# Experts stage: operand pairs of 16-bit floats in place of pairs of rounded 32-bit floats

## The chip, the cores and the metric

The kernel runs on one core of one Trainium2 chip. The metric is device time in microseconds, from launch to end. Three runs of the kernel before took 2695.33, 2695.63 and 2698.02 us, median 2695.63. One further execution was profiled: 2697.68 us, with a span of 2696.0 us between its first and last instruction.

## The reference, cut to what matters

Four layers follow each other over a batch of 16 sequences of 256 tokens with 256 features: a gated recurrence, a mixture of experts, a scan with a short convolution, and two transformer layers with windowed attention. The change lies in the second, which takes the recurrence's output, 4096 tokens, and sends each to two of eight experts with room for 1075 rows each:

```python
buf = jnp.zeros((E, C + 1, D), xf.dtype).at[e_ord, pos].add(x_disp)[:, :C]
h = jax.nn.gelu(jnp.einsum('ecd,edh->ech', buf, W1) + b1[:, None, :], approximate=False)
y = jnp.einsum('ech,ehd->ecd', h, W2) + b2[:, None, :]
```

with D = 256, a hidden width of 1024 and E = 8. All inputs are 32-bit floats. The results are weighted, summed per token and added to the input.

## The kernel before, in words

The stages are separate blocks of one program, with a barrier between them: `gated_recurrence` (256 steps), `route` (which writes the rows into their expert's slots in DRAM), `experts` (line 451), `combine_and_scan`, and `transformer`. In `experts` every product of two 32-bit matrices is made of three matmuls. Each operand is split into `hi`, the value rounded to the matmul's own reduced 32-bit format (`F32R`), and `lo`, the rest in the same format; the products are hi by hi, hi by lo and lo by hi, in the order of `HALVES` (line 488), all summed in the same PSUM bank. The recurrence does the same with pairs of 16-bit floats, with weights scaled by 256.

The work is cut into 24 chunks of 360 slot rows, three per expert (`CPE`), six per pass of the loop (`CB`), since the weights' buffers alternate between two experts. The first pass and the last are written out, the two between them are a loop on each engine. Each engine has its own program, and they meet in semaphores:

- SP (line 491) loads both weight matrices of an expert (1 MB each) as soon as the split of the ones before has read the raw tiles, and the rows of a chunk (360 KB) into one of three buffers `rin`.
- PE (line 530) goes per chunk through `up` (line 539: 8 groups of 6 matmuls, stationary a 128 x 128 tile of W1, moving the 360 columns of `xin`, one PSUM bank of three per group), `turn` (line 531: six transposes of the next chunk's rows into `p_t`), and `down` of the chunk before (line 554: 3 groups of 24 matmuls, stationary 120 columns of `hid`, moving the 256 columns of W2). `up` waits at its start for the split rows and, once per expert, for the split W1, and in each group for the gelu three groups back. `down` waits for the split gelu rows, and in each group for the bias addition of the chunk before.
- ACT (line 586) applies gelu with its bias to each group's bank (line 602), into one of three `gelu` tiles, and waits for the group's sum and for the split of the gelu three groups back.
- DVE (line 606) makes all splits. Per chunk: `split_hidden` (line 624, eight pairs of a cast L629 and a subtraction L631), `take` (line 609, L612 and L614, the next chunk's rows out of PSUM), in four of six chunks `weights_split` (line 616, L620 and L622, one weight matrix of the next expert), and `bias` (line 633, L638, three additions out of PSUM for the chunk before).
- POOL (line 664) stores the finished rows, one transfer per chunk.

The order of the work on each engine is that of the program text; nothing is planned by costs.

Of the kernel before, what the change touches and what calls it, by code (L numbers as in the profile page):

```python
# [8 lines left out]
F32 = mybir.dt.float32  # L9
F16 = mybir.dt.float16  # L10
F32R = mybir.dt.float32r
# [5 lines left out]
D = 256  # L17
T = B * L
P = 128
KD = D // P  # L20
# [291 lines left out]
HID = 1024  # L312
KH = HID // P
CAP = int(round(TOP * T * 1.05 / E))
CHUNK = 360
SUB = CHUNK // 3
CPE = -(-CAP // CHUNK)
# [133 lines left out]
def experts(nc, ctx, mem, A):  # L451
# [6 lines left out]
    sb = lambda n, s, d=F32: ctx.enter_context(nc.sbuf_tensor(n, s, d))  # L458
# [1 line left out]
    sem = lambda n: ctx.enter_context(nc.semaphore(n))  # L460
    ident, slots, ydram = mem["ident"], mem["slots"], mem["ydram"]
    w1_raw, w2_raw = sb("w1_raw", [P, KD, HID]), sb("w2_raw", [P, KH, D])
    w1 = [[sb(f"w1_{h}{q}", [P, KD, HID], F32R) for h in ("hi", "lo")] for q in range(2)]
    w2 = [[sb(f"w2_{h}{q}", [P, KH, D], F32R) for h in ("hi", "lo")] for q in range(2)]
    b1 = [sb(f"b1_{q}", [P, KH]) for q in range(2)]
    b2 = [sb(f"b2_{q}", [P, D]) for q in range(2)]
    rin = [sb(f"rin{q}", [SUB, 3, D]) for q in range(3)]
    xin = [[sb(f"xin_{h}{q}", [P, KD, CHUNK], F32R) for h in ("hi", "lo")] for q in range(2)]
    gelu = [sb(f"gelu{q}", [P, CHUNK]) for q in range(3)]
    hid = [[sb(f"hid_{h}{q}", [P, KH, CHUNK], F32R) for h in ("hi", "lo")] for q in range(2)]  # L470
    yout = [sb(f"yout{q}", [SUB, 3, D]) for q in range(2)]
    p_t = pb("p_t", [P, KD, 512])
    p_h = [pb(f"p_h{q}", [P, CHUNK]) for q in range(3)]
    p_y = [pb(f"p_y{q}", [SUB, D]) for q in range(3)]
    w_in, b_in, w_hi, w_split = [sem("w1_in"), sem("w2_in")], [sem(f"b_in{q}") for q in range(2)], sem("w_hi"), sem("w_split")
# [10 lines left out]
    sv = slots.rearrange("(a s p) d -> a p s d", p=SUB, s=3)  # L486
    yv = ydram.rearrange("(a s p) d -> a p s d", p=SUB, s=3)
    HALVES = ((0, 0), (0, 1), (1, 0))

    @blk.sync  # L490
    def _(sp):
# [93 lines left out]
    @blk.scalar  # L585
    def _(act):
        for timed, dram, _ in orders:
            for tt in range(TT):

                act.dma_start(dram.rearrange("(m t) b k h -> t b m (k h)", t=TT)[tt],  # L590
                              timed[tt * B:(tt + 1) * B, :, :, :].rearrange("b m k h -> b m (k h)")).then_inc(order_written, 16)
        act.sem_inc(gelu_ready, 3)
        act.sem_inc(h_ready, 3)
        with act.Fori(0, NI) as i:
            for c in range(CB):
                if c % CPE == 0:
                    act.wait_ge(b_in[c // CPE], 32 * i + 32)
                for j in range(KH):
                    u = c * KH + j
                    act.wait_ge(h_sum, KH * CB * i + u + 1)  # L600
                    act.wait_ge(h_ready, KH * CB * i + u + 1)
                    nc.scalar.activation(gelu[u % 3][:, :], p_h[u % 3][:, :], ACT.Gelu,  # L602
                                         bias=b1[c // CPE][:, j:j + 1]).then_inc(gelu_ready, 1)

    @blk.vector
    def _(dve):
        dve.sem_inc(y_ready, 3 * CB)

        def take(i, c):
            hi, lo = xin[c % 2]  # L610
            dve.wait_ge(turned, CB * i + CB + c + 1)
            nc.vector.tensor_copy(hi[:, :, :], p_t[:, :, 0:CHUNK]).then_inc(xin_hi, 1)  # L612
            dve.wait_ge(xin_hi, CB * i + c + 1)
            nc.vector.tensor_tensor(lo[:, :, :], p_t[:, :, 0:CHUNK], hi[:, :, :].bitcast(F32), ALU.subtract).then_inc(xin_ready, 1)  # L614

        def weights_split(i, q, n):
            e = i * 2 + q
            raw, (hi, lo) = ((w1_raw, w1[q]), (w2_raw, w2[q]))[n]
            dve.wait_ge(w_in[n], 16 * e + 16)
            nc.vector.tensor_copy(hi[:, :, :], raw[:, :, :]).then_inc(w_hi, 1)  # L620
            dve.wait_ge(w_hi, 2 * e + n + 1)
            nc.vector.tensor_tensor(lo[:, :, :], raw[:, :, :], hi[:, :, :].bitcast(F32), ALU.subtract).then_inc(w_split, 1)  # L622

        def split_hidden(i, c):
            hi, lo = hid[c % 2]
            for j in range(KH):
                u = c * KH + j
                dve.wait_ge(gelu_ready, KH * CB * i + u + 4)
                nc.vector.tensor_copy(hi[:, j, :], gelu[u % 3][:, :]).then_inc(h_hi, 1)  # L629
                dve.wait_ge(h_hi, KH * CB * i + u + 1)  # L630
                nc.vector.tensor_tensor(lo[:, j, :], gelu[u % 3][:, :], hi[:, j, :].bitcast(F32), ALU.subtract).then_inc(h_ready, 1)  # L631

        def bias(i, c):
            if not (isinstance(i, int) and i == 0 and c < 2):
                dve.wait_ge(y_stored[c % 2], 16 * (CB // 2 * i + c // 2))
            for s in range(3):
                dve.wait_ge(y_sum, 3 * (CB * i + c) + s + 1)
                nc.vector.tensor_tensor(yout[c % 2][:, s, :], p_y[s][:, :], b2[c // CPE][0:SUB, :], ALU.add).then_inc(y_ready, 1)  # L638

        def body(i, first=False, tail=False):  # L640
            for c in range(CB):
# [66 lines left out]
def combine_and_scan(nc, ctx, mem, A):  # L708
# [253 lines left out]
    def _(pe):  # L962
# [14 lines left out]

        HALVES = ((0, 0), (0, 1), (1, 0))

# [95 lines left out]
def transformer(nc, ctx, mem, A):  # L1075
# [90 lines left out]

    HALVES = ((0, 0), (0, 1), (1, 0))

# [690 lines left out]
```

## Time and profile before

| | |
|---|---|
| median of 3 runs | 2695.63 us (2695.33 to 2698.02) |
| profiled execution | 2697.68 us |
| its span, first to last instruction | 2696.0 us |
| busy over the span: PE, DVE, ACT, POOL | 2281.7, 1792.0, 1036.7, 658.8 us |
| PE busy share of the span | 85% |
| mean granted TensorE clock over the span | 0.94 |
| experts stage, first `up` matmul to last `down` matmul | 686.71 to 1099.90 us |

The profile is that of one execution. Times are in us from the first instruction of the span, durations of one instruction in ns. PE is TensorE's matmuls, PEld its loads of the stationary operand, DVE is VectorE, ACT ScalarE, POOL GpSimd, SP SyncE; a q behind the name is the engine's sequencer. L564 is line 564 of the kernel. Of a group of instructions the profile gives line, engine, operation, tiles written and read, shape, count, then busy us and mean ns, and the idle time of the engine before them with who ended it. Matmuls are pipelined, so that the busy spans of neighbours overlap, and the ends are modelled: the distance between two starts is what a matmul costs. The clock is the share of full speed that TensorE was granted, 1.00 for 2.4 GHz and 0.50 for 1.2 GHz.

### The profile page before, as it was taken

How to read it: one execution, taken by the hardware profiler on the slowest of the kernel's cores; microseconds unless marked ns; L12 is line 12 of the kernel's file. 1: busy time of each engine (PE TensorE's matmuls, PEld its weight loads, DVE VectorE, ACT ScalarE, POOL GpSimd, SP SyncE). 2: the span in 40 equal slices, each digit the busy share in tenths (PEclk: the TensorE clock that was granted, in tenths of full speed). 3: DMA queues.
4: the chain of work that ended last, by engine and by line, in shares of the span. 5: the costliest groups of instructions: out<-in, count | busy, mean ns of one | idle time of the engine just before them, and what ended most of it. 6: DMA issues, size and time to landing. Idle time of an engine off the chain costs nothing.

```text
span 2696.0 us, 56710 instructions
## 1 busy us (share of the span) xinstructions
PE 2281.7 (85%) x22074; PEld 1844.2 (68%) x22074; DVE 1792.0 (66%) x5382; ACT 1036.7 (38%) x3115; POOL 658.8 (24%) x518
## 2 busy tenths in 40 slices
PE   6888888800799999677679999999898999999997
PEld 5777777700799999555357666667666676666675
DVE  4555555520777676588566877787876778877874
ACT  2333333300222222134243455554444444555542
POOL 0000000044000000387143312233523332233430
PEclk9999999965899999788788999999998899999999
DMA  5000000014423221332200000000001000000000
GB/s 220 3 3 3 3 3 3 3 66 100 116 77 103 86 69 41 90 107 68 71 1 1 1 1 1 1 1 1 24 9 36 12 13 9 17 17 17 13 16 16
DMA packets 62350, 97.33 MB, mean 36 GB/s; under 512 B 13851, under 2 KB 47215, under 8 KB 61023
## 3 DMA queue, kind: packets, MB, share of 16 engines
q1 hardware_dynamic: 48919, 68.24, 8.0%
q0 software_dynamic: 8832, 25.64, 3.1%
q8 instruction: 167, 2.74, 0.4%
q10 hardware_dynamic: 4352, 0.07, 0.2%
q14 instruction: 80, 0.66, 0.1%
HBM read 59.38 MB, written 34.54 MB: 35 GB/s over the span
## 4 chain that ended last, share of the span: by engine, by line
PE 29%; DVE 15%; ACT 4%; issue 2%; POOL 0%; DMA 0%; ACTq 0%; DVEq 0%; POOLq 0%
PE bank L1340 6%; PE bank L1356 5%; PE bank L1414 4%; PE bank L1313 3%; PE bank L1390 2%; DVE qk_rows L1602 2%; PE bank L1403 2%; DVE ss L1607 2%; PE bank L1383 2%; PE bank L1381 1%; PE bank L1369 1%; DVE pr L1647 1%; DVE xn_raw L1674 1%; DVE pr L1635 1%; DVE rs L1605 1%
## 5 line engine op out<-in xcount | busy, mean ns | idle before, releaser
L1258 POOL TENSOR_TENSOR qk_rows<-qk_rows,rs 128x512 f32<-128x512 f32 x128 | 165.0, 1289 | 812.1 <-DVE rs L1606 812.1
L602 ACT ACTIVATE gelu<-p_h,b 128x360 f32<-128x360 f32 x192 | 107.8, 561 | 289.7 <-PE p_h L550 289.7
L446 POOL DMA_INDIRECT slots<-rows,put x64 | 62.5, 977 | 585.1 <-DVEq L1781 565.9
L1635 DVE CUSTOM_DVE_ANT_0 pr<-bank,mask 128x128 f32<-128x128 f32 (+1 forms) x512 | 158.3, 348 | 65.0 <-PE bank L1383 62.7
L1313 PE MATMUL bank<-wqkv_hi,hs_hi 128*128 128x512 f32 x384 | 165.9, 432 | 12.4 <-DVE wqkv_lo L1179 12.4
L1340 PE MATMUL bank<-xn_hi,w1f_hi 128*128 128x512 f32 (+1 forms) x352 | 147.4, 419 | 27.1 <-ACT on L1508 21.8
L564 PE MATMUL p_y<-w_hi,hid_hi 128*120 128x256 f32 x576 | 162.9, 283 | 0.0
L1531 ACT ACTIVATE sq<-bank 128x512 f32<-128x512 f32 x128 | 76.4, 597 | 223.3 <-PE bank L1313 180.2
L564 PE MATMUL p_y<-w_hi,hid_lo 128*120 128x256 f32 x576 | 161.5, 280 | 0.0
L564 PE MATMUL p_y<-w_lo,hid_hi 128*120 128x256 f32 x576 | 161.4, 280 | 0.0
L271 DVE SCALAR_TENSOR_TENSOR keep<-t_f,cell 128x32 f32<-128x32 f32 x256 | 49.5, 193 | 159.8 <-ACT t_f L208 159.8
L208 ACT ACTIVATE t_f<-p_f 128x32 f32<-128x32 f32 x256 | 50.4, 197 | 269.0 <-PE p_f L136 269.0
L1313 PE MATMUL bank<-wqkv_hi,hs_lo 128*128 128x512 f32 x384 | 153.7, 400 | 0.0
L1313 PE MATMUL bank<-wqkv_lo,hs_hi 128*128 128x512 f32 x384 | 153.7, 400 | 0.0
L1263 POOL TENSOR_TENSOR qk_rows<-qk_rows,rn 128x512 f32<-128x512 f32 x128 | 150.3, 1209 | 11.4 <-ACT rn L1542 11.4
L1390 PE MATMUL bank<-ident,pr 128*128 128x128 f32 x768 | 112.4, 283 | 42.2 <-DVE pT L1653 28.4
L1340 PE MATMUL bank<-xn_lo,w1f_hi 128*128 128x512 f32 (+1 forms) x352 | 141.8, 403 | 0.0
L1340 PE MATMUL bank<-xn_hi,w1f_lo 128*128 128x512 f32 (+1 forms) x352 | 141.1, 401 | 0.0
L1390 PEld LDWEIGHTS bank<-ident,pr 128*128 128x128 f32 x768 | 84.4, 142 | 82.7 <-DVE pr L1648 62.3
L550 PE MATMUL p_h<-xin_hi,w_hi 128*128 128x360 f32 x384 | 127.6, 332 | 8.1 <-DVE w_lo L622 5.4
L136 PE MATMUL p_f<-h_hi,wr_hi 128*128 128x16 f16 x1024 | 70.6, 179 | 70.4 <-DVE h_hi L279 70.4
L1573 ACT ACTIVATE pr<-pr,mx 128x256 f32<-128x256 f32 x256 | 127.2, 497 | 0.0
(281 smaller groups left out, 7391.2 us busy)
## 6 DMA issues: line engine op xcount, KB each, us to landing
w_raw<-in_L_ffn_W SPq DMA_DIRECT2D x16, 1024.0 KB, 7.4
slots<-zero SPq DMA_DIRECT2D x9, 960.0 KB, 21.3
rin<-slots SPq DMA_DIRECT2D x24, 360.0 KB, 4.0
expert_rows<-yout POOLq DMA_DIRECT2D x24, 360.0 KB, 4.2
xt<-in_xT_tb SPq DMA_DIRECT2D x4, 1024.0 KB, 9.8
xr<-in_x_rows SPq DMA_DIRECT2D x8, 512.0 KB, 4.3
x_kept<-x SPq DMA_DIRECT2D x16, 256.0 KB, 2.5
x_chunk<-x_kept SPq DMA_DIRECT2D x16, 256.0 KB, 2.8
```

Of the source, the lines that this page charges most:

```text
L550: last = nc.tensor.matmul(out, w1[q][a][:, k, j * P:(j + 1) * P], xin[c % 2][b][:, k, :], start=(k == 0 and a + b == 0), stop=(k == KD - 1 ...
L564: last = nc.tensor.matmul(p_y[s][:, :], hid[c % 2][a][:, j, s * SUB:(s + 1) * SUB], w2[q][b][:, j, :], start=(j == 0 and a + b == 0), stop ...
L602: nc.scalar.activation(gelu[u % 3][:, :], p_h[u % 3][:, :], ACT.Gelu, bias=b1[c // CPE][:, j:j + 1]).then_inc(gelu_ready, 1)
L1258: nc.gpsimd.tensor_tensor(t, t, rs[m % 2][:, :], ALU.add).then_inc(added, 1)
L1263: nc.gpsimd.tensor_tensor(heads(t), heads(t), rn[:, m // 2, m % 2, :].unsqueeze(2).broadcast_to([P, HEADS, DH]), ALU.mult).then_inc(normed, 1)
L1313: last = mm(bank[QB(m)][:, :], tok, wqkv[b][:, k, w * INNER:(w + 1) * INNER], start=(k == 0 and a + b == 0), stop=(k == KD - 1 and a == 1))
L1340: last = mm(out, w1[a][:, k, o:o + size], xn[b][:, k, :], start=(k == 0 and a + b == 0), stop=(k == KD - 1 and a == 1))
L1356: last = mm(bank[DOWN_BANKS[m]][:, :], w2[a][0:FSZ[c], c, m * P:(m + 1) * P], hh[b][c][0:FSZ[c], :], start=(c == 0 and a + b == 0), stop=( ...
L1390: last = tr(bank[PT_BANKS[g]][:, c * P:(c + 1) * P], pr[g][b % 3][:, c * P:(c + 1) * P], ident[:, :])
L1414: last = mm(bank[m][:, :], wo[a][:, c, m * P:(m + 1) * P], oT[b][:, c, :], start=(c == 0 and a + b == 0), stop=(c == HC - 1 and a == 1))
L1573: S(t[:, WIN:SC], t[:, WIN:SC], ACT.Exp, scale=-1.0, bias=mx[:, b, g, 1:2], accum_out=rsum[:, b, g, 1:2]).then_inc(probs_ready, 1)
L1635: last = V.tensor_tensor_reduce(out=pr[g][b % 3][:, i:j], in0=bank[S_BANKS[g]][:, i:j], in1=mask[:, i:j], scale=-1.0, scalar=3e38, op0=ALU ...
```

## The change

In `experts` the split weights, the split rows and the split gelu rows become pairs of 16-bit floats (`F16`). Weights are multiplied by 64 on the way, in the cast and in the subtraction, and the results by 1/64, in the gelu's scale and in the bias addition. Number, order and shapes of all instructions stay; three of them change their form: L620 (cast to multiplication), L622 (subtraction to multiplication and subtraction), L638 (addition to multiplication and addition). The transposes of `turn` and their inputs stay 32-bit.

```diff
-    w1 = [[sb(f"w1_{h}{q}", [P, KD, HID], F32R) for h in ("hi", "lo")] for q in range(2)]
-    w2 = [[sb(f"w2_{h}{q}", [P, KH, D], F32R) for h in ("hi", "lo")] for q in range(2)]
+    w1 = [[sb(f"w1_{h}{q}", [P, KD, HID], F16) for h in ("hi", "lo")] for q in range(2)]
+    w2 = [[sb(f"w2_{h}{q}", [P, KH, D], F16) for h in ("hi", "lo")] for q in range(2)]
...
-    xin = [[sb(f"xin_{h}{q}", [P, KD, CHUNK], F32R) for h in ("hi", "lo")] for q in range(2)]
+    xin = [[sb(f"xin_{h}{q}", [P, KD, CHUNK], F16) for h in ("hi", "lo")] for q in range(2)]
...
-    hid = [[sb(f"hid_{h}{q}", [P, KH, CHUNK], F32R) for h in ("hi", "lo")] for q in range(2)]
+    hid = [[sb(f"hid_{h}{q}", [P, KH, CHUNK], F16) for h in ("hi", "lo")] for q in range(2)]
...
+    W_SCALE = 64.0
...
-                                         bias=b1[c // CPE][:, j:j + 1]).then_inc(gelu_ready, 1)
+                                         bias=b1[c // CPE][:, j:j + 1], scale=1.0 / W_SCALE).then_inc(gelu_ready, 1)
...
-            nc.vector.tensor_tensor(lo[:, :, :], p_t[:, :, 0:CHUNK], hi[:, :, :].bitcast(F32), ALU.subtract).then_inc(xin_ready, 1)
+            nc.vector.tensor_tensor(lo[:, :, :], p_t[:, :, 0:CHUNK], hi[:, :, :], ALU.subtract).then_inc(xin_ready, 1)
...
-            nc.vector.tensor_copy(hi[:, :, :], raw[:, :, :]).then_inc(w_hi, 1)
+            nc.vector.tensor_scalar(hi[:, :, :], raw[:, :, :], W_SCALE, None, ALU.mult).then_inc(w_hi, 1)
...
-            nc.vector.tensor_tensor(lo[:, :, :], raw[:, :, :], hi[:, :, :].bitcast(F32), ALU.subtract).then_inc(w_split, 1)
+            nc.vector.scalar_tensor_tensor(lo[:, :, :], raw[:, :, :], W_SCALE, hi[:, :, :], ALU.mult, ALU.subtract).then_inc(w_split, 1)
...
-                nc.vector.tensor_tensor(lo[:, j, :], gelu[u % 3][:, :], hi[:, j, :].bitcast(F32), ALU.subtract).then_inc(h_ready, 1)
+                nc.vector.tensor_tensor(lo[:, j, :], gelu[u % 3][:, :], hi[:, j, :], ALU.subtract).then_inc(h_ready, 1)
...
-                nc.vector.tensor_tensor(yout[c % 2][:, s, :], p_y[s][:, :], b2[c // CPE][0:SUB, :], ALU.add).then_inc(y_ready, 1)
+                nc.vector.scalar_tensor_tensor(yout[c % 2][:, s, :], p_y[s][:, :], 1.0 / W_SCALE, b2[c // CPE][0:SUB, :],
+                                               ALU.mult, ALU.add).then_inc(y_ready, 1)
```

## Rows read from the trace of the kernel before

**Rows 1.** The page, the span in 40 slices: granted TensorE clock in tenths.
```profile
PEclk9999999965899999788788999999998899999999
```

**Rows 2.** Stretches of the stage: busy us of each engine, clock, DMA share, GB/s.
```profile
686.70:690.10 3.40, 3.39 (x11) 3.39 (x12) 3.37 (x3) 0.56 (x1) 0.00 (x0) 0.50 0.00 0
...
700.30:703.70 3.40, 3.40 (x14) 3.40 (x13) 3.33 (x4) 0.94 (x2) 0.00 (x0) 0.50 0.18 39
703.70:1083.00 379.30, 379.30 (x2807) 378.78 (x2807) 269.35 (x500) 105.64 (x185) 17.19 (x22) 1.00 0.25 77
735.39:752.38 16.99, 16.99 (x128) 16.97 (x127) 13.41 (x23) 4.49 (x8) 0.80 (x1) 1.00 0.09 23
```

**Rows 3.** Who waited for whom, 676 to 1120: us in total, times, longest.
```profile
ACT gelu L602 <- PE p_h L550: 289.7, 192, 9.5
...
PE p_h L550 <- DVE w_lo L622: 5.4, 1, 5.4
```

**Rows 4.** Timeline behind the experts stage, SP: start us, us, instruction.
```profile
1106.99 0.33 SPq L760 DMA_DIRECT2D rot_tabs<-in_rot_tabs  x1
```

**Rows 5.** Timeline of PE over one chunk: start us, us, instruction.
```profile
820.34 0.33 PE L550 MATMUL p_h<-xin_hi,w_hi 128*128 128x360 f32 x1
...
828.23 0.78 PE L536 MATMUL p_t<-ident,rin 120*128 120x120 f32 x6
828.77 0.36 PE L564 MATMUL p_y<-w_hi,hid_hi 128*120 128x256 f32 x1
...
837.33 0.33 PE L550 MATMUL p_h<-xin_hi,w_hi 128*128 128x360 f32 x1
```

**Rows 6.** Timeline of PE at the stage's start, clock at 0.50.
```profile
688.08 0.50 PE L550 MATMUL p_h<-xin_lo,w_hi 128*128 128x360 f32 x1
...
689.88 0.42 PE L550 MATMUL p_h<-xin_lo,w_hi 128*128 128x360 f32 x1
```

**Rows 7.** Groups by form, 686 to 1101 us: busy us, mean ns, idle before.
```profile
L564 PEld LDWEIGHTS p_y<-w_lo,hid_hi 128*120 128x120 f32 x576 | 104.7, 182 | 0.0
...
L631 DVE TENSOR_TENSOR hid_lo<-gelu,hid_hi 128x360 fp32r<-128x360 f32 x192 | 102.5, 534 | 6.6
...
L550 PEld LDWEIGHTS p_h<-xin_hi,w_lo 128*128 128x128 f32 x384 | 73.0, 190 | 0.0
L629 DVE CAST hid_hi<-gelu 128x360 fp32r<-128x360 f32 x192 | 69.3, 361 | 36.2 <-ACT gelu L602 25.7
...
L620 DVE CAST w_hi<-w_raw 128x2048 fp32r<-128x2048 f32 x15 | 18.3, 1217 | 0.0
L536 PE MATMUL p_t<-ident,rin 120*128 120x120 f32 x138 | 17.9, 265 | 0.0
```

**Rows 8.** Timeline of PE over the stage's last 144 matmuls, first and last.
```profile
1083.08 0.28 PE L564 MATMUL p_y<-w_hi,hid_hi 128*120 128x256 f32 x1
...
1099.90 0.28 PE L564 MATMUL p_y<-w_hi,hid_lo 128*120 128x256 f32 x1
```

**Rows 9.** Groups of DVE by form, 0 to 20 us.
```profile
L242 DVE CAST wr_hi<-wr 128x1536 f16<-128x1536 f32 x1 | 1.0, 960 | 0.0
...
L238 DVE TENSOR_SCALAR wr<-wr 128x1024 f32<-128x1024 f32 x1 | 0.7, 694 | 7.5 <-DMA wk<-in_L_cond_Wk 7.5
```

**Rows 10.** Timeline of PE in the recurrence; left out: two rows, one, three.
```profile
301.92 0.25 PE L136 MATMUL p_g<-h_lo,wr_hi 128*128 128x16 f16 x4
...
302.24 0.25 PE L136 MATMUL p_o<-h_lo,wr_hi 128*128 128x16 f16 x4
...
302.42 0.29 PE L136 MATMUL p_g<-xs_hi,wk_lo 128*128 128x64 f16 x2
...
302.85 0.29 PE L136 MATMUL p_o<-xs_lo,wk_hi 128*128 128x64 f16 x2
```

**Rows 11.** The recurrence's transposes, tile p_rows: ns min, median, max.
```profile
L175 PEld LDWEIGHTS p_rows<-ident,h_tile x64: 183/211/226, 42.0 to 542.0; 128*128 128x128 f32 x64
```

**Rows 12.** The attention stage's transposes, line 1369: ns min, median, max.
```profile
L1369 PEld LDWEIGHTS bank<-ident,qk_rows x512: 137/140/230, 1363.9 to 2610.2; 128*128 128x128 f32 x171
```

## The prediction, made before the change was run

> **What bounds the kernel now.** I took the page's slices for the clock [rows 1], then the stretches of the experts stage, the only stage that the diff touches [rows 2]. Between 703.70 and 1083.00 us PE is busy for 379.30 of 379.30 us, with the granted clock at 1.00, which is 2.4 GHz; two stretches of 3.40 us ran at 0.50 (1.2 GHz), with 11 and 14 matmuls in them. DVE is busy for 269.35 of the same 379.30 us, ACT for 105.64. The waits tell it from the other side [rows 3]: PE's longest wait for another engine there is 5.4 us, for the first split weights, while ACT waits 289.7 us for PE. So the stage lasts as long as PE's own stream, and the next one stands rigidly behind it: its first instruction comes at 1106.99 [rows 4], once the last chunk is through. What PE saves here, the end saves.
>
> Busy durations of matmuls overlap and are no prices, so I read their starts [rows 5]. `up` has 48 matmuls of 360 columns per chunk, from 820.34 to the transposes at 828.23: 7.89 us, 164.4 ns each. Six transposes take 0.54 us. `down` has 72 matmuls of 256 columns, from 828.77 to 837.33: 8.56 us, 118.9 ns each. A chunk is 16.99 us, and there are 24. At a column per cycle of 2.4 GHz these matmuls would take 150.0 and 106.7 ns, so each carries 14.4 and 12.2 ns beyond its columns. That excess is all that narrower operands can take away: the stream already goes at a column per cycle, in three products, and the number of matmuls does not change.
>
> **The excess, the only large term.** Three rows tell where it lies. At the lower clock the same `up` matmuls start at 688.08 and, six later, at 689.88 [rows 6]: 300 ns each, which is 360 / 1.2 with nothing on top. Six transposes of plain 32-bit rows, 120 columns at half the rate of the others, fill 0.78 us [rows 5] with 0.265 us for the last [rows 7]: starts 103 ns apart, 120 / 1.2 and 3 more. The excess is large only where four-byte columns go at 2.4 GHz. Nor is it traffic of the other engines: the last 144 matmuls of `down`, with DVE nearly idle, go from 1083.08 to 1099.90 [rows 8], 117.6 ns each over 143 steps, one ns below the busy chunks. Two-byte columns at 2.4 GHz move as many bytes as four-byte ones at 1.2 GHz. I therefore price a 16-bit matmul at its columns and 2.5 ns, the middle of 2 and 3 (the 103 is made of rounded numbers): 152.5 ns for `up`, 109.2 for `down`. No row shows a 16-bit matmul at 2.4 GHz for certain; this is the bound on the side of the gain, from neighbours in this very stage. On the other side stand the present 164.4 and 118.9, which is no gain, and a price above them (rival 3). I take the gaining end because rows 5 and 6 are nearest in byte rate and in shape.
>
> Sum. `up`: 24 x 48 = 1152 matmuls, less the 25 at the lower clock, 1127 x 11.9 ns = 13.4 us. `down`: 24 x 72 = 1728 x 9.7 ns = 16.8 us. Together 30.2 us; a chunk falls from 16.99 to 7.32 + 0.54 + 7.86 = 15.72 us.
>
> **The vector engine as cover.** Its operations keep their number and shapes; prices for 16-bit outputs come from the recurrence [rows 9]. The cast of 1536 elements to 16 bits takes 960 ns, the rounding cast of 2048 takes 1217 [rows 7]: half a cycle of 0.96 GHz per element and some 150 ns each, so every `hi` costs what it did. The multiplying form that replaces the weight cast took 694 ns for 1024 elements [rows 9], 32-bit to 32-bit, the same double rate. Bounds for it on 2048: 1217 as now, or, if a 16-bit output lost the double rate, the page's slower rate, 2048 / 0.96 + 150 = 2280; I take 1217, as the cast to 16 bits keeps its rate. Subtractions read two tensors and go at an element per cycle already (534 ns for 360 [rows 7]: 375 and 159); in the recurrence 16-bit outputs of theirs are no dearer, and I give them nothing. The scaled bias addition and the gelu's scale add one constant to an instruction that is there: nothing, hidden under PE in any case, and at most some tens of ns each if not.
>
> Does the cover hold? In a chunk with a weight split DVE is busy for 13.41 us [rows 2]; it would have 15.72. Within `up` PE ends a group every 7.32 / 8 = 0.915 us, while a pair of split operations lasts 0.361 + 0.534 = 0.895 [rows 7], their ends overlapping in part; three gelu and three sum buffers lie between. ACT has one gelu of 0.56 us to do in that time. After `up` DVE has a pair or two, the next rows and in 16 of 24 chunks one weight split, and then the bias additions, of which PE needs each only a whole chunk later. Even with 1.07 us more for the split, 14.5 stays below 15.72. So nothing of DVE surfaces, except at the start, where the first product waits for w1's split: unchanged, or 1.07 us in the bad case. No DMA and no wait is added, and the queues of SP and POOL do the same work in the same order.
>
> The profiled execution took 2697.68 us (span 2696.0, 1.7 around it); less 30.2 is 2667.5. The median of the runs, 2695.63, lies 2.05 below the profiled one, so I predict 2665. What a measurement of this kernel can tell from no change is some 0.2%, 5.4 us.
>
> **Rivals.** (1) Only one of the products gains. `down` has stationary tiles of 120 columns, whose loads take 182 ns against 190 for 128 [rows 7]; as its stream is short, it may be the load that sets the 118.9, which then stays: 13.4 us gained, 2682. The other way round 16.8, 2679. Against it: the excess grows with the stream (14.4 at 360, 12.2 at 256), where a load limit would bite the shorter one harder. 0.11.
>
> (2) No gain: the excess belongs to each pair of a load and a matmul at 2.4 GHz, whatever the width, so that the change doesn't do what it seems to. For it: the quiet tail gains 1 ns only, so nothing outside PE makes it. Against it: the 2 to 3 ns of the transposes, which load too. 2695 within 3. 0.09.
>
> (3) Slower: the load of a 16-bit stationary tile doesn't hide behind the stream at 2.4 GHz. The recurrence has the only 16-bit matmuls. Those of 16 columns start 26.7 ns apart (12 in 0.32 us), those of 64 columns 53.7 (8 in 0.43) [rows 10], and the clock's slices say 9 there [rows 1]. At 2.4 GHz 64 columns take 26.7, and 26.7 more would be a load in the open. Then `up` takes 176.7 ns, 12.3 more (13.9 us over 1127), and `down` 133.4, 14.5 more (25.1 us): 2734.6. It decides as soon as more than about 10 ns of a load show. Against it: 16 columns would then take 6.7 + 26.7 = 33.4 and take 26.7; both spacings fit if columns went at 1.2 GHz (53.3) with a load of 26.7 hidden beneath. And the loads of the recurrence's transposes take 211 ns in the median [rows 11], those of the same operation in attention 140 and 230 at most [rows 12], the attention stage being mostly at the upper clock. So I take the recurrence to run at the lower level whatever its slices show. 0.12.
>
> The Trainium skill, "TensorE: Matmul & The Clock Gate", section "Back-to-back issue gap", speaks against the change in the same way: it has pairs of a load and a matmul of 128 columns at about 81 ns, 27.7 above their columns. The same page, "Weight-path perf modes", lets the fast load be taken only for 128 weights of a type other than FP32; if only such a load were in the open, only `up` would pay, and with `down` as it is the estimate would be 2709.5. No row of this case shows either at 2.4 GHz.
>
> (4) The granted clock stays at the lower level for longer, as in the 3.40 us at 700.30: 136 ns more per `up` matmul that falls into it, so 100 matmuls cost 13.6 us. 0.02.
>
> **How the numbers follow.** Both products gain about their excess: 0.66, by itself 2657 to 2673 (a third of the excess may stay, and the stages behind, whose clock moves in the slices [rows 1], may land a few us otherwise). Rival 1: 0.11. Rival 2: 0.09. Rival 3: 0.12. Rival 4: 0.02. The range 2656 to 2684 holds the forecast and rival 1, 0.77, and the part of rival 2 where a little is gained. Faster: 0.78. Same: 0.08, rival 2. Slower: 0.14, rivals 3 and 4.
>
> **What would show it.** Right: starts of L550 some 152.5 ns apart and of L564 109.2, a chunk of 15.7 us, PE without idle time in the stage, DVE's durations as they are, and the first instruction of the next stage near 1077 instead of 1107. Wrong in size: one of the spacings stays. Wrong in sign: spacings near 177 and 133. Wrong in the cover: PE idle before L550 or L564, released by hid_lo, xin_lo or yout. The later stages should keep their lengths to a few us; if they don't, the sum above is not the whole.

## The result and the profile after

The changed kernel takes 2664.3 us (median of 4 runs, 2663.87 to 2666.0), the kernel before 2695.48 on the same chip: a ratio of 0.9885 (95% interval 0.9873 to 0.9897), 31.2 us less. The profiled execution took 2664.42 us. In the changed kernel the lines of the stage have moved by one: L551 is the `up` product, L565 `down`, L603 the gelu, L621 and L623 the weight split, L630 and L632 the split of gelu.

The page after, its span, the busy time of each engine (share of the span, instructions) and the clock in 40 slices:

```profile
span 2662.7 us, 56710 instructions
...
PE 2249.4 (84%) x22074; PEld 1749.6 (66%) x22074; DVE 1787.1 (67%) x5382; ACT 1037.6 (39%) x3115; POOL 659.3 (25%) x518
...
PEclk9999999999999999788779999999998999999999
```

The same number of matmuls; PE's busy time fell by 32 us, DVE's by 5. The stage in stretches, to be held against [rows 2] (the last line is one chunk with a weight split in it):

```profile
701.20:1053.50 352.30, 352.30 (x2805) 293.69 (x2804) 267.32 (x499) 105.49 (x184) 17.13 (x22) 1.00 0.28 83
...
730.05:745.85 15.80, 15.80 (x128) 13.21 (x126) 13.29 (x23) 4.49 (x8) 0.80 (x1) 1.00 0.09 24
```

PE is still busy without a gap. It does the 2805 matmuls of that stretch in 352.30 us, where 2807 took 379.30. A chunk is 15.80 us and holds its 13.29 us of DVE. The waits from 660 to 1120 us (who waited for whom: us, times, longest), beside [rows 3]:

```profile
ACT gelu L603 <- PE p_h L551: 262.6, 192, 8.8
...
PE p_h L551 <- DVE w_lo L623: 5.4, 1, 5.4
```

PE's wait for the first weights is the same 5.4 us, and ACT waits 27 us less for PE. The timeline of PE across one chunk, beside [rows 5], start us, us, instruction:

```profile
721.57 0.78 PE L537 MATMUL p_t<-ident,rin 120*128 120x120 f32 x6
722.19 0.27 PE L565 MATMUL p_y<-w_hi,hid_hi 128*120 128x256 f16 x1
722.30 0.27 PE L565 MATMUL p_y<-w_lo,hid_hi 128*120 128x256 f16 x1
722.41 0.27 PE L565 MATMUL p_y<-w_hi,hid_lo 128*120 128x256 f16 x1
```

The `up` before these transposes began at 714.25 and the next one at 730.05: `up` takes 7.32 us or 152.5 ns a matmul, the transposes 0.62, `down` 7.86 or 109.2. From one record to the next the starts now lie 152 to 153 and 109 to 110 ns apart (5th to 95th percentile); before they scattered from 158 to 171 and from 113 to 124. The groups by form from 684 to 1070 us (busy us, mean ns | idle before), beside [rows 7]:

```profile
L565 PEld LDWEIGHTS p_y<-w_lo,hid_hi 128*120 128x120 f16 x576 | 76.6, 133 | 0.0
...
L630 DVE CAST hid_hi<-gelu 128x360 f16<-128x360 f32 x192 | 70.2, 366 | 24.1 <-ACT gelu L603 24.0
L551 PEld LDWEIGHTS p_h<-xin_hi,w_lo 128*128 128x128 f16 x384 | 38.0, 99 | 21.7 <-issue 0.5
...
L623 DVE SCALAR_TENSOR_TENSOR w_lo<-w_raw,w_hi 128x2048 f16<-128x2048 f32 x16 | 36.7, 2292 | 0.5
...
L621 DVE TENSOR_SCALAR w_hi<-w_raw 128x2048 f16<-128x2048 f32 x15 | 18.2, 1216 | 0.0
```

DVE's prices hardly moved: the multiplying form that replaces the cast costs 1216 ns where the cast cost 1217. The loads on PE are shorter, 99 ns instead of 190 and 133 instead of 182, but loads lie beside the stream. The next stage begins at (timeline of SP):

```profile
1076.00 0.33 SPq L762 DMA_DIRECT2D rot_tabs<-in_rot_tabs  x1
```

**Where the 33.3 us of span went.** From the first `up` to the start of the last `down` matmul the stage took 413.19 us before and takes 384.59: 28.6 us, which is 24 chunks at 1.19. Of the rest, 2.3 us lie before the stage, whose first matmul came at 684.37 instead of 686.71, and 2.3 behind its last matmul (1596.1 us to the end of the span before, 1593.8 after). Both ends are stages that the change doesn't touch. Over the eleven profiled executions of this case whose other stages are those of before, the first matmul came between 684.0 and 687.1, and the part behind was 1591 to 1596 us, in no order that follows what was changed. The 2.3 us before the stage are there already at its very first instruction of PE, the transposes of the first rows (677.51 us instead of 679.85), and from there to the first `up` matmul it is 6.86 us in both kernels. I take these 4.7 us for scatter from one execution to the next. That is argued from the spread, not shown for this pair.

### The profile page after: what moved, and what is told of

Same layout as the page of the kernel before. It is cut to its first block, busy times and chain, and to the rows that moved or that the text cites. A ratio compares the mean times of both kernels' runs of the same rounds, so it can differ in the third digit from the quotient of the medians.

```text
span 2662.7 us, 56710 instructions
## 1 busy us (share of the span) xinstructions
PE 2249.4 (84%) x22074; PEld 1749.6 (66%) x22074; DVE 1787.1 (67%) x5382; ACT 1037.6 (39%) x3115; POOL 659.3 (25%) x518
## 4 chain that ended last, share of the span: by engine, by line
PE 29%; DVE 16%; ACT 4%; issue 2%; POOL 0%; DMA 0%; ACTq 0%; DVEq 0%; POOLq 0%
PE bank L1342 6%; PE bank L1358 5%; PE bank L1416 4%; PE bank L1315 3%; PE bank L1392 2%; DVE qk_rows L1604 2%; PE bank L1405 2%; DVE ss L1609 2%; PE bank L1385 2%; PE bank L1383 2%; PE bank L1371 1%; DVE pr L1649 1%; DVE xn_raw L1676 1%; DVE pr L1637 1%; DVE rs L1608 1%
## 5 line engine op out<-in xcount | busy, mean ns | idle before, releaser
L603 ACT ACTIVATE gelu<-p_h,b 128x360 f32<-128x360 f32 x192 | 107.8, 562 | 262.6 <-PE p_h L551 262.6
L1315 PE MATMUL bank<-wqkv_hi,hs_hi 128*128 128x512 f32 x384 | 165.7, 432 | 12.9 <-DVE wqkv_lo L1181 12.9
L1533 ACT ACTIVATE sq<-bank 128x512 f32<-128x512 f32 x128 | 76.5, 597 | 223.2 <-PE bank L1315 180.2
L565 PE MATMUL p_y<-w_hi,hid_hi 128*120 128x256 f16 x576 | 157.0, 273 | 0.0
L565 PE MATMUL p_y<-w_hi,hid_lo 128*120 128x256 f16 x576 | 157.0, 273 | 0.0
L565 PE MATMUL p_y<-w_lo,hid_hi 128*120 128x256 f16 x576 | 156.9, 272 | 0.0
L551 PE MATMUL p_h<-xin_hi,w_hi 128*128 128x360 f16 x384 | 122.8, 320 | 8.2 <-DVE w_lo L623 5.4
```

The source lines that it names most:

```text
L551: last = nc.tensor.matmul(out, w1[q][a][:, k, j * P:(j + 1) * P], xin[c % 2][b][:, k, :], start=(k == 0 and a + b == 0), stop=(k == KD - 1 ...
L565: last = nc.tensor.matmul(p_y[s][:, :], hid[c % 2][a][:, j, s * SUB:(s + 1) * SUB], w2[q][b][:, j, :], start=(j == 0 and a + b == 0), stop ...
L1315: last = mm(bank[QB(m)][:, :], tok, wqkv[b][:, k, w * INNER:(w + 1) * INNER], start=(k == 0 and a + b == 0), stop=(k == KD - 1 and a == 1))
```

## The experiments

The length of the stage, first `up` to the start of the last `down` matmul, leaves that scatter out. It has one of its own of up to 1.3 us: e7, e10 and e13 below have the experts stage of the changed kernel, which took 383.3, 383.7 and 384.35 us in them and 384.59 after. The difference lies in the first two chunks, in which the clock rises after a different number of matmuls and, in some executions, falls once more; from the third on every chunk takes the same 15.80 us. A difference of a microsecond between two stages therefore says nothing, and the chunk is the sharper measure. The length stands here beside the times and the distances of starts:

| kernel | us | stage, us | `up`, ns | `down`, ns |
|---|---|---|---|---|
| before | 2695.48 | 413.19 | 164.5 | 117.7 |
| after | 2664.3 | 384.59 | 152.5 | 109.1 |
| e1_forms | 2696.16 | 412.48 | 164.5 | 117.6 |
| e2_up16 | 2681.67 | 399.71 | 152.5 | 117.7 |
| e3_down16 | 2680.44 | 398.79 | 164.4 | 109.1 |
| e4_narrow_load | 2693.99 | 411.60 | 162.8 | 117.5 |
| e6_stride | 2671.57 | 392.03 | 152.5 | 113.3 |
| e11_stride_both | 2675.48 | 393.14 | 152.5 | 114.3 |
| e12_stride_stationary | 2663.65 | 384.59 | 152.5 | 109.2 |

The distances are means over records inside a run of equal matmuls, at the upper clock; e4, e5, e6, e9, e11 and e12 have one execution each.

**e1_forms: only the forms of the vector and scalar instructions.** All tiles stay 32-bit; the scaling by 64 and its four changed instructions are in, of which two are shown.

```diff
-            nc.vector.tensor_copy(hi[:, :, :], raw[:, :, :]).then_inc(w_hi, 1)
+            nc.vector.tensor_scalar(hi[:, :, :], raw[:, :, :], W_SCALE, None, ALU.mult).then_inc(w_hi, 1)
...
-            nc.vector.tensor_tensor(lo[:, :, :], raw[:, :, :], hi[:, :, :].bitcast(F32), ALU.subtract).then_inc(w_split, 1)
+            nc.vector.scalar_tensor_tensor(lo[:, :, :], raw[:, :, :], W_SCALE, hi[:, :, :].bitcast(F32), ALU.mult, ALU.subtract).then_inc(w_split, 1)
```

> The changed forms alone: weights times 64 and back as in the change, but all pairs stay F32R (the 32-bit rounded format). Theory (the gain lies in PE's 16-bit operands only): starts of up stay 164.5 ns apart and of down 117.7 (from the second matmul of a chunk on), chunk 16.99 us, time that of before, within 3 us of 2695.5. Rival (the rewritten vector operations moved a wait): some of the 31 us would show here.

Measured: 2696.16 us against 2695.07, ratio 1.0001 (0.9992 to 1.0011). The forms bring and cost nothing that these runs could tell from no change, and the chunk is the same 16.99 us, so that the gain is the type's.

**e2_up16 and e3_down16: one product at a time.** In e2 only `w1` and `xin` are 16-bit, in e3 only `w2` and `hid`.

```diff
-    w2 = [[sb(f"w2_{h}{q}", [P, KH, D], F16) for h in ("hi", "lo")] for q in range(2)]
+    w2 = [[sb(f"w2_{h}{q}", [P, KH, D], F32R) for h in ("hi", "lo")] for q in range(2)]
...
-    hid = [[sb(f"hid_{h}{q}", [P, KH, CHUNK], F16) for h in ("hi", "lo")] for q in range(2)]
+    hid = [[sb(f"hid_{h}{q}", [P, KH, CHUNK], F32R) for h in ("hi", "lo")] for q in range(2)]
```

> Only w1 and xin are 16-bit pairs, w2 and hid stay F32R. Theory (each product gains by its own excess): up at 152.5 ns, down at 117.7, gain 1127 x 12.0 ns = 13.5 us, time 2682. Rival (only a stage wholly in 16 bits gains, or the load of down sets the pace): no gain or all of it, 2695 or 2664.

> Only w2 and hid are 16-bit pairs, w1 and xin stay F32R. Theory: down at 109.1 ns, up at 164.5, gain 1728 x 8.6 ns = 14.8 us, time 2680.5; with e2 the two gains add up to that of the change, 28 to 29 us in the stage. Rival (stationary tiles of 120 columns gain nothing): 2695.

Measured: 2681.67 us, ratio 0.995 (0.9933 to 0.9966), and 2680.44, ratio 0.9948 (0.9932 to 0.9965). The stage is 13.5 and 14.4 us shorter than before; together 27.9, of 28.6 with both, which is as near as two stages can be compared. The timeline of PE over one chunk of e2, whose `up` is 16-bit:

```profile
731.17 0.33 PE L551 MATMUL p_h<-xin_hi,w_hi 128*128 128x360 f16 x1
...
738.50 0.78 PE L537 MATMUL p_t<-ident,rin 120*128 120x120 f32 x6
739.04 0.36 PE L565 MATMUL p_y<-w_hi,hid_hi 128*120 128x256 f32 x1
...
747.59 0.33 PE L551 MATMUL p_h<-xin_hi,w_hi 128*128 128x360 f16 x1
```

and of e3, whose `down` is:

```profile
734.26 0.41 PE L551 MATMUL p_h<-xin_hi,w_hi 128*128 128x360 f32 x1
...
742.23 0.78 PE L537 MATMUL p_t<-ident,rin 120*128 120x120 f32 x6
742.85 0.27 PE L565 MATMUL p_y<-w_hi,hid_hi 128*120 128x256 f16 x1
...
750.63 0.41 PE L551 MATMUL p_h<-xin_hi,w_hi 128*128 128x360 f32 x1
```

Their chunks are 16.42 and 16.37 us, 0.57 and 0.62 less than 16.99, and 0.57 + 0.62 is the 1.19 of both. The two gains are separate and add up. Rival 1, only one product gains, falls.

**e4_narrow_load: is the 32-bit excess the load's?** From the kernel before, with the two products of `up` that hold a `lo` loading 64 stationary columns of each 128. It leaves out those products for the other 64 hidden units of each group, and turns the order of the products round in the second half of a group.

```diff
-                    for a, b in HALVES:
-                        last = nc.tensor.matmul(out, w1[q][a][:, k, j * P:(j + 1) * P], xin[c % 2][b][:, k, :],
+                    for a, b in HALVES if k == 0 else HALVES[::-1]:
+                        m = P if a + b == 0 else P // 2
+                        last = nc.tensor.matmul(out[0:m, :], w1[q][a][:, k, j * P:j * P + m], xin[c % 2][b][:, k, :],
```

> The kernel before, all F32R, but the four lo products of each up group use only the first 64 of the 128 stationary columns (the other 64 hidden units get hi by hi only). Theory (the excess belongs to the four-byte moving columns at 2.4 GHz): starts after a narrow load stay near 164.5 ns, time that of before. Rival (the excess is the 32-bit stationary load, which shows in part): half the load, starts at 152 to 157 ns where the load is narrow, up to 768 x 12 ns = 9 us faster.

Measured: the narrow load itself takes 136 ns instead of 190. `up` stands at 162.8 ns instead of 164.5, with no nearer distances where the load is narrow (161.6 to 165.6 by place in the group; before 160.4 to 167.9), and a chunk takes 16.90 us instead of 16.99. Half the load takes at most 2 ns of the 14.5. The greater part of the excess is therefore not the length of the stationary load.

**e5_short16 and e9_short32: streams too short to hide a load.** In e5 (from after) one of the three products of `up` streams its 360 columns as 64, 64, 64 and 168, and one of `down` its 256 as 64, 64 and 128, each piece with a load of its own. e9 is the same cut in 32-bit floats, from the kernel before.

```diff
+                        for s0, s1 in ((0, CHUNK),) if b == 0 else ((0, 64), (64, 128), (128, 192), (192, CHUNK)):
+                            last = nc.tensor.matmul(out[:, s0:s1], w1[q][a][:, k, j * P:(j + 1) * P], xin[c % 2][b][:, k, s0:s1],
...
+                        for s0, s1 in ((0, D),) if b == 0 else ((0, 64), (64, 128), (128, D)):
+                            last = nc.tensor.matmul(p_y[s][:, s0:s1], hid[c % 2][a][:, j, s * SUB:(s + 1) * SUB], w2[q][b][:, j, s0:s1],
```

> The changed kernel with one product of three cut into short pieces, each with its own load: in up the product with xin_lo goes in columns 64, 64, 64 and 168, in down the one with w2_lo in 64, 64 and 128. Nothing is left out. Theory (the recurrence runs at 1.2 GHz, and a load of 128 16-bit columns hides at 2.4 GHz): pieces of 64 columns in up start 29 ns apart, 64 / 2.4 and 2.5, not 53 as in the recurrence. Rival 3 of the prediction (a load of 26.7 ns shows at 2.4 GHz when the stream is as short as the load): 53 ns. For down, with loads of 120 columns, a slower load would show as 50 ns or more behind pieces of 64.

> The same cuts in the kernel before, all F32R. Theory: the load of 128 32-bit columns takes about as long as one column per 1.2 GHz cycle, 107 ns, as the load's own 190 ns against 99 ns for 16 bits suggest, so pieces of 64 columns start some 105 ns apart; at 256 and 360 columns it is hidden and the excess is the stream's. Rival (the load is never what counts): 64 / 2.4 and 12, some 39 ns.

Measured: e5 2707.36 us, e9 3063.37. The timeline of PE in e5, in `up` and, behind the mark, in `down` (a row with x4 or x3 is the cut product; what it cost is the distance to the next row):

```profile
722.60 0.32 PE L552 MATMUL p_h<-xin_hi,w_hi 128*128 128x360 f16 x1
722.75 0.32 PE L552 MATMUL p_h<-xin_lo,w_hi 128*128 128x64 f16 x4
722.91 0.32 PE L552 MATMUL p_h<-xin_hi,w_lo 128*128 128x360 f16 x1
...
1009.91 0.27 PE L567 MATMUL p_y<-w_hi,hid_hi 128*120 128x256 f16 x1
1010.02 0.33 PE L567 MATMUL p_y<-w_lo,hid_hi 128*120 128x64 f16 x3
1010.19 0.27 PE L567 MATMUL p_y<-w_hi,hid_lo 128*120 128x256 f16 x1
```

In `up` the four pieces take 0.16 us like the one whole matmul: by their records 29, 29, 29 and 73 ns. Sixty-four columns at 2.4 GHz are 26.7 ns, so a load of 128 columns of 16-bit floats hides under even these. In `down` the three pieces take 0.17 us instead of 0.11, by their records 28, 55 and 83 ns, in all 166: three loads of 120 columns, one behind the other at some 55 ns each. Such a load shows behind 64 columns, though never behind 256. Here the cut costs 57 ns for each of 576 products, 33 of the 39 us that the stage of e5 is longer than after's. So rival 3 had a real mechanism in it, but one that decides where a stream is shorter than some 55 ns, by this estimate 130 columns, far from the 256 and 360 of this stage.

In e9, the timeline of PE in `down`:

```profile
1421.25 0.28 PE L566 MATMUL p_y<-w_hi,hid_hi 128*120 128x256 f32 x1
1421.37 0.43 PE L566 MATMUL p_y<-w_lo,hid_hi 128*120 128x64 f32 x3
1421.63 0.33 PE L566 MATMUL p_y<-w_hi,hid_lo 128*120 128x256 f32 x1
1421.80 0.28 PE L566 MATMUL p_y<-w_hi,hid_hi 128*120 128x256 f32 x1
```

The three pieces take 0.26 us, and the whole matmul behind them 0.17 instead of 0.12. A 32-bit load of 120 columns takes 102 ns between 64-column pieces, one of 128 columns 108 to 112 in `up`. Before the change these loads were hidden, with little to spare under the 117.7 of `down`. The windows of e9 (columns as in [rows 2]) tell of a second cost that nobody had forecast; the last two hold a chunk each, of 223 matmuls:

```profile
700.00:1000.00 300.00, 297.84 (x1971) 297.21 (x1971) 117.01 (x212) 43.95 (x77) 6.32 (x8) 0.77 0.14 44
...
763.30:812.40 49.10, 49.10 (x223) 49.05 (x223) 10.05 (x21) 4.49 (x8) 0.87 (x1) 0.50 0.06 16
1405.50:1431.70 26.20, 26.20 (x223) 26.19 (x223) 10.05 (x21) 4.50 (x8) 0.78 (x1) 1.00 0.06 15
```

PE is busy for 297.84 of the 300 us, and the granted clock is 0.77 on the mean where the kernel before had 1.00 and e5 0.99. The mean hides the two levels: the clock is at 0.50 from the stage's start to 838.9 us and again from 1064.6 to 1234.9, and at 1.00 for the rest of the stage. This parts the 370 us by which the stage of e9 (783.3 us) is longer than before's. At the upper level 24 chunks would take some 630 us, 217 more than before; that is the price of the cut and its loads. The other 150 us or so are the lower clock's. Both are estimates from the two chunks shown. The clock fell at 1064.6 after PE had stood still for 2.2 us; in e5 a stop of 2.3 us at the same chunk was followed by 3.4 us at 0.50 and no more. That open 32-bit loads kept the clock down in e9 is argued from this pair, of one execution each, and from the one-column matmuls at the end of these experiments.

**e6_stride, e11_stride_both, e12_stride_stationary: bytes apart or the type itself?** From after: `w2`, the moving operand of `down`, at every second 16-bit place, so that its columns lie four bytes apart as in the kernel before (e6); the same of the stationary `hid` alone (e12); both (e11).

```diff
-    w2 = [[sb(f"w2_{h}{q}", [P, KH, D], F16) for h in ("hi", "lo")] for q in range(2)]
+    w2 = [[sb(f"w2_{h}{q}", [P, KH, 2 * D], F16)[:, :, 0:2 * D:2] for h in ("hi", "lo")] for q in range(2)]
```

> The changed kernel with the moving operand of down (w2, hi and lo) stored at every second 16-bit place, so that its columns are four bytes apart though two are used. Theory (it is the bytes passed over per column at 2.4 GHz): down's starts go back from 109.1 to about 117.7 ns, 14.8 us slower, 2679. Rival (it is the 32-bit type and not the distance in memory): 109.1 ns, 2664 to 2666.

> As e6_stride, and the stationary operand of down (hid) is stored at every second 16-bit place as well. Theory (all of the excess is the distance in memory of what PE reads, e6 showed the moving half of it, 4.2 of 8.6 ns): down's starts near 117.7 ns. Rival (the rest belongs to the 32-bit type): they stay at 113.3 ns.

> Only hid at every second 16-bit place, w2 dense. Theory as for e11: some 113 ns, half of the excess by the stationary operand. Rival: 109.1 ns, the stationary operand's distance costs nothing.

Measured for `down`: 113.3 ns (e6), 114.3 (e11), 109.2 (e12), against 109.1 packed and 117.7 in 32 bits. The distance in memory of the moving columns brings back 4.2 of the 8.6 ns, with a scatter of only 112 to 114; that of the stationary ones brings back nothing by itself and 1 ns on top. The theory behind e11 (some 117.7 ns) and the one behind e12 (some 113) both missed. About 3.4 of the 8.6 ns belong to something else in the 32-bit matmul, its load or its pass through the array. A matmul with one operand of each type, which would part those two, was not tried.

**e7_qkv16: the same edit where PE waits for others.** From after: `wqkv` (scaled by 64) and `hs` in 16-bit pairs in the transformer stage, 1152 matmuls of 512 columns.

```diff
-    wqkv = split("wqkv", [P, KD, 3 * INNER]); wo = split("wo_a", [P, HC, D])
+    wqkv = [sb(f"wqkv_{h}", [P, KD, 3 * INNER], F16) for h in ("hi", "lo")] + [sb("wqkv_raw", [P, KD, 3 * INNER])]
...
+        if w is wqkv:
+            v.tensor_scalar(w[2][:, :, :], w[2][:, :, :], W_SCALE, None, ALU.mult).then_inc(wqkv_scaled, 1)
```

> The changed kernel and beyond it the transformer's qkv product (384 x 3 matmuls of 512 columns, 231 ns apart before) as pairs of 16-bit floats: wqkv times 64, the v rows times 1/64 on their way out of PSUM, q and k are normalized anyway. Theory: 512 / 2.4 and 2.5 = 215.8 ns, 1152 x 15 = 17 us off, 2647, where PE sets the pace of that stage. Rival (vector or GpSimd work, the scaling of the second layer's weights on GpSimd above all, takes it back): 2655 to 2670.

Measured: 2675.58 us, ratio 0.9928 (0.9911 to 0.9944), so 11 us more than after, and slower than the theory and the rival both had it. The windows of one turn of the attention loop, first after, then e7 (columns as in [rows 2]):

```profile
1559.50:1637.80 78.30, 74.97 (x415) 54.34 (x415) 62.27 (x178) 40.49 (x109) 24.37 (x20) 1.00 0.00 1
```

```profile
1561.10:1639.10 78.00, 73.86 (x416) 47.80 (x415) 62.13 (x178) 40.33 (x109) 24.14 (x20) 1.00 0.00 1
```

The matmuls did get faster, 216 ns from start to start instead of 231 in the median. But the turn, in which PE has 3.3 us without work, is only 0.3 us shorter, PE's idle time has grown to 4.1, and some turns take 79.5. What is dearer stands at the change of layers, in POOL's group:

```profile
L1181 POOL TENSOR_SCALAR wqkv_raw<-wqkv_raw 128x3072 f32<-128x3072 f32 x1 | 8.3, 8304 | 0.1
```

The turn across that boundary went from 85.4 to 91.3 us. PE's wait for the first layer's `wqkv_lo`, behind the same scaling on DVE, grew from 12.9 to 14.4 us. The scaling, which the experts stage gets for nothing inside DVE's instructions, is here an instruction of its own. That it stands on the path is shown for the first layer, and for the second read from the place of the longer turn.

**e10_down_wo16 and e13_w1_too: the other products of the transformer.** e10, from after: `w2f`, `hh`, `wo` and `oT` in 16-bit pairs, unscaled, with the raw weights in a place of their own. e13, from e10: `w1f` and `xn` too, and with them the sums of `w1f` with the bias of the norm, once per layer, from pairs of the bias.

```diff
-    w1 = split("w1f", [P, KD, W1_COLS]); w2 = split("w2f", [P, FK, D])
+    w1 = split("w1f", [P, KD, W1_COLS]); w2 = [sb(f"w2f_{h}", [P, FK, D], F16) for h in ("hi", "lo")] + [sb("w2f_raw", [P, FK, D])]
```

```diff
-                        for a in range(2):
-                            last = mm(bank[7][0:size, j:j + 1], w1[a][:, k, o:o + size].bitcast(F32), lgb[:, att[0], 1, k:k + 1],
+                        for a, b in HALVES:
+                            last = mm(bank[7][0:size, j:j + 1], w1[a][:, k, o:o + size], lb[b][:, att[0], k:k + 1],
```

> The changed kernel and beyond it the transformer's w2 and wo products (576 and 384 matmuls of 512 columns, on the chain that ends last) as pairs of 16-bit floats, unscaled. Theory: starts within a run at 215.8 instead of 231 ns; if PE's stream sets the pace there, 960 x 15 = 14 us off, 2650. Rival (as in e7: the period of that stage is set by waits between engines): within 3 us of 2664.

> As e10, and the transformer's w1 products too (352 x 3 matmuls of 512 columns, their bias sums from 16-bit pairs), unscaled. Theory (what counts is whether the matmuls stand on the chain; w1's stand there with 6% of the span): 1056 x 15 = 16 us more than e10, 2625, and more where loads of 32 bits showed between matmuls of another shape. Rival (as in e7, waits set the period): 2641.

Measured: e10 2640.9 us, ratio 0.9808 (0.9791 to 0.9824), 23 less than after; e13 2594.63 against 2697.82, ratio 0.9622 (0.9606 to 0.9638), faster than both kernels of this case; both gained more than expected (2650 and 2625). The windows of one turn, e10 and then e13:

```profile
1557.30:1633.80 76.50, 73.03 (x416) 48.78 (x415) 62.16 (x178) 40.48 (x109) 24.39 (x20) 1.00 0.00 1
```

```profile
1540.30:1615.90 75.60, 71.72 (x416) 43.16 (x415) 61.98 (x178) 40.43 (x109) 24.27 (x20) 1.00 0.00 1
```

A turn falls from 78.3 to 76.5 and to 75.6 us; from the first turn's start to the sixteenth's it is 1228.3 us after, 1207.0 in e10, 1159.9 in e13. In e10 the matmuls with `w2f` go from 279 to 232 ns from start to start inside a run of them (mean), those with `wo` from 253 to 219, which is more than the 17.7 ns that 231 lies above 512 columns. The gain beyond that comes from a part of the distances: of 321 with `wo` 64 lie between 320 and 350 ns and the rest near 234, and in e10 all but one lie below 240. That the 32-bit loads were partly in the open there is my reading, and no run parts it. Of e13's further 46 us the greater part lies in two turns, 89.1 to 73.3 and 102.1 to 85.6 us, those with the bias sums. The instructions that make these sums after (count: ns min/median/max, first and last start), then in e13:

```profile
L1484 PE MATMUL bank<-lgb,w1f_hi x88: 165/284/352, 1382.1 to 2058.8; 128*128 128x1 f32 x80, 128*106 128x1 f32 x8
L1484 PEld LDWEIGHTS bank<-lgb,w1f_lo x88: 192/303/333, 1382.2 to 2059.1; 128*128 128x128 f32 x80, 128*106 128x106 f32 x8
```

```profile
L1491 PE MATMUL bank<-lb_hi,w1f_hi x44: 163/163/188, 1382.4 to 2011.3; 128*128 128x1 f16 x40, 128*106 128x1 f16 x4
L1491 PEld LDWEIGHTS bank<-lb_lo,w1f_hi x44: 95/96/129, 1382.4 to 2011.3; 128*128 128x128 f16 x40, 128*106 128x106 f16 x4
```

They run on plain 32-bit floats, in one column, with nothing that could hide their loads: 88 matmuls take 13.65 and 14.30 us in the two layers, and 66 in 16 bits take 1.78 each. That is 24 us, and DVE's next step, the sum with the bias, waits for it (26.6 us of such waits after, 2.2 in e13). The windows of the first layer's sums after show that the loads are not all of it:

```profile
1382.10:1387.20 5.10, 5.10 (x48) 5.07 (x46) 0.91 (x2) 0.00 (x0) 0.00 (x0) 1.00 0.00 0
1387.20:1395.90 8.70, 8.70 (x45) 8.70 (x44) 0.00 (x0) 0.00 (x0) 0.00 (x0) 0.50 0.00 0
```

PE has no gap, and yet the granted clock falls from 1.00 to 0.50 half way, as it does in the second layer. The starts lie 111 to 112 ns apart before it and 213 to 214 behind. At the upper level all 176 would have taken some 20 us (176 x 112 ns, an estimate), so that 8 of the 28 us are the clock's. In e10, where it fell as well, they took 16.1 and 15.9 us, 28 us more than in e13; in e13 it stayed at 1.00.

## Why the prediction was right, and where its sum was off

- **PE sets the stage, and the next one stands rigidly behind it.** Held: PE busy 352.30 of 352.30 us, and the next stage's first instruction comes 7.0 us behind the start of the last `down` matmul, where it came 7.1 behind it before. It comes 31.0 us earlier, at 1076.0, forecast near 1077; that this agrees to 1 us is partly luck, as 2.3 of the 31.0 us are the earlier start of the stage and 28.6 its gain.
- **A 16-bit matmul costs its columns and 2.5 ns.** Held: 152.5 and 109.1 ns, forecast 152.5 and 109.2, and 28 to 29 for 64 columns in e5 (29.2). It had been taken from a 300 ns distance at the lower clock and from transposes at 103 ns, and held at the upper clock. The rows gave 0 and 3 ns; the 2 in "the middle of 2 and 3" is in none of them, so that the hit to a tenth of a ns is partly luck (1 ns more or less on 2855 matmuls is 2.9 us). `up` gained 13.5 us alone, forecast 13.4.
- **The term that was mis-sized is `down`'s.** "118.9 ns each" divides the distance from the first `down` record to the next `up` by 72, and the first record starts too early. The timeline before:

```profile
743.28 0.78 PE L536 MATMUL p_t<-ident,rin 120*128 120x120 f32 x6
743.82 0.36 PE L564 MATMUL p_y<-w_hi,hid_hi 128*120 128x256 f32 x1
744.02 0.29 PE L564 MATMUL p_y<-w_lo,hid_hi 128*120 128x256 f32 x1
744.14 0.28 PE L564 MATMUL p_y<-w_hi,hid_lo 128*120 128x256 f32 x1
```

  The first `down` matmul stands 29 ns behind the last transpose, which itself needs 102, and the second 0.20 us behind the first. After the change the first one stands 103 ns behind the transpose. So 0.08 us of every chunk belonged to the transposes, whose price doesn't change: 0.54 + 8.56 became 0.62 + 7.86. From the third matmul on `down` was at 117.7 ns, and each gained 8.6 instead of 9.7: 14.9 us over 1728, not 16.8. The same slip is behind "the quiet tail gains 1 ns only": the tail's 117.6 is the busy chunks' 117.7, and the evidence drawn from it for rival 2 and against traffic was no difference at all. Instead of 30.2 us the stage gave 28.6.
- **The excess is the byte rate of the stream.** Right in direction and only half shown: e6 brings back half of what `down` gained by the columns' distance alone, e4 leaves at most 2 of 14.5 ns to the length of the load, and 3.4 of 8.6 ns stay without a name.
- **DVE holds as cover, its forms cost nothing.** Held: 13.29 us in a chunk of 15.80, 1216 ns for the form that might have lost the double rate, and e1 at a ratio of 1.0001.
- **The stages around keep their lengths to a few us.** They gave 4.7 us of scatter, where the text allowed a few us and the sum had none. This is why the profiled execution, at 2664.42, lies 3 us under the 2667.5 of the sum although the stage gave less than forecast. The median at 2664.3 beside 2665 is in part two errors that cancel.
- **Rivals 1 and 2** fell by e2 and e3: each product gains for itself, and about its excess.
- **Rival 3** fell by e5, and the reading of the recurrence by which I kept it small was right. The windows from 200 to 500 us of the kernel before and, behind it, of e1, which has the same recurrence:

```profile
200.00:500.00 300.00, 260.44 (x6752) 236.52 (x6749) 156.08 (x957) 112.48 (x608) 0.00 (x0) 1.00 0.01 3
```

```profile
200.00:500.00 300.00, 260.26 (x6744) 236.12 (x6742) 156.32 (x961) 112.58 (x608) 0.00 (x0) 0.50 0.01 3
```

  The same work in the same time, once with a clock of 1.00 in the column and once with 0.50: one of the two must be wrong. e5 says which, as there matmuls of the same shape, 64 columns behind a 16-bit load of 128, start 29 ns apart at the upper clock. So the recurrence's 64 columns in 53.7 ns are columns at 1.2 GHz. By the Trainium skill, "TensorE: Matmul & The Clock Gate", section "Back-to-back issue gap", pairs of a load and a matmul of 128 columns stand some 81 ns apart in a sustained stream; the trace of e5 does not agree for 16-bit loads of 128 columns, with 64 columns every 29 ns and 168 columns in 73 ns; it has 55 ns for each load of 120. The formula of the same section for an isolated matmul, columns / 2.4 + 2.5 ns, is what the sustained stream of this kernel shows at 64, 256 and 360 columns. The case that the prediction works out beside it, in which only `up` with its 128 stationary columns pays (2709.5), has the two products the wrong way round: the load that comes into the open first is that of `down`, with 120 columns.
- **Rival 4.** The stretches at the lower clock stayed as short as they were (3.40 us at 697.80 after, 3.40 at 700.30 before; e1, e7, e10 and e11 do not have the second one at all). That a stretch can last is seen in e9, with 170 us at 0.50.

## What to carry to other kernels

Where TensorE is the bound and streams 32-bit rounded operands at the upper clock, a matmul of 256 to 512 columns took 7 to 8% longer here than with 16-bit operands (117.7, 164.5 and 231 ns against 109.1, 152.5 and 216), and splitting into 16-bit pairs takes that away without any change to the order of work; where a vector instruction is there already, the scale is free in it, and as an instruction of its own on the path it can cost more than all matmuls gain, as in e7. Look first at small 32-bit matmuls that nothing hides: 176 matmuls of one column cost 28 us here, 8 of them by a clock that fell under them, as much as the whole experts stage gave. And take the price of a matmul from the distance of starts inside a run of equal ones, never from a run's ends.

## What the runs showed of the hardware that was not expected

- A 16-bit load of 128 columns hides under 64 streamed columns (29 ns), while one of 120 columns takes 55 ns; 32-bit loads take 102 (120 columns) and 108 to 112 ns (128 columns).
- The granted clock can be at 0.50 while PE is busy almost all the time. In e9 it was there for 322 of the stage's 783 us, in which PE stood idle for 2 us, and under the one-column 32-bit matmuls it fell from 1.00 to 0.50 in each of the two layers. In both, 32-bit loads stood in the open; the same cut in 16 bits (e5) left the stage at 0.99, and the 16-bit sums of e13 stayed at 1.00. Of the 370 us that e9 added to the stage some 217 are the loads' and some 150 the clock's, by the estimate above.
- A 16-bit moving operand whose columns lie four bytes apart costs 113.3 ns for 256 columns instead of 109.1; for a stationary one the distance costs nothing.
- The column of the granted clock can say 1.00 where the spacing of the matmuls shows 1.2 GHz. At the start of the stage after (windows, then the same place in e5):

```profile
684.30:687.50 3.20, 3.13 (x11) 1.64 (x12) 3.17 (x3) 0.56 (x1) 0.00 (x0) 1.00 0.00 0
```

```profile
684.00:688.00 4.00, 2.02 (x13) 1.33 (x14) 3.97 (x3) 0.01 (x1) 0.00 (x0) 0.50 0.00 0
```

  In the first, matmuls of 360 columns start 0.30 us apart (684.65, 684.95, 685.25), which is 1.2 GHz. Distances of starts are the safer reading of the two.
